# Outer taps of six convolution pairs per group moved from TensorE to GpSimd, with six buffers of sums

**Trace summary.** How to read it: one execution, slowest core, us unless ns; L and a number is a source line. 1 busy time by engine, 2 the same in 40 slices (tenths; PEclk the granted TensorE clock), 3 DMA queues, 4 the chain that set the end, 5 groups by cost and what they waited for, 6 DMA issues and landing times.

```text
span 1207.6 us, 24472 instructions; the slowest of 8 cores (1202.7 to 1207.6 us)
## 1 busy us (share of the span) xinstructions
PE 1077.6 (89%) x7878; PEld 753.3 (62%) x7910; DVE 968.1 (80%) x1714; ACT 763.8 (63%) x1251; POOL 152.6 (13%) x389
## 2 busy tenths in 40 slices
PE   1147677899999999999999999999999999999887
PEld 1035466676776777777676767777677676766333
DVE  3768667848889898989888888989898988878873
ACT  4456788666767667675757675767666675636630
POOL 0003820201102020202010110102020200000000
PEclk9998899899999999999999999999999999999999
DMA  8965826211211112121102121211212110011111
GB/s 281 337 226 198 277 101 214 88 36 36 71 36 50 58 36 71 36 71 36 51 21 71 36 71 36 71 36 36 71 36 71 36 36 25 12 36 49 57 65 58
DMA packets 20028, 97.90 MB, mean 81 GB/s; under 512 B 1984, under 2 KB 1984, under 8 KB 14400
## 3 DMA queue, kind: packets, MB, share of 16 engines
q1 hardware_dynamic: 19904, 96.35, 23.4%
HBM read 79.56 MB, written 16.78 MB: 80 GB/s over the span
## 4 chain that ended last, share of the span: by engine, by line
PE 77%; DVE 7%; DMA 4%; issue 4%; POOL 4%; ACT 2%; SPq 1%; DVEq 0%; POOLq 0%; ACTq 0%
PE psE L424 17%; PE psF L424 17%; PE psA L385 16%; PE psB L385 16%; PE psD L410 3%; PE psC L410 3%; DMA sb_raw<-w1r 3%; POOL sb_diag L1193 2%; DMA sb_raw<-w2r 1%; PE psG L471 1%; SPq L287 1%; PE psG L361 1%; PE psH L361 1%; DVE sb_h L775 1%; DVE sb_bst L612 1%
## 5 line engine op out<-in xcount | busy, mean ns | idle before, releaser
L424 PE MATMUL psE<-sb_w2q,sb_h 128*128 128x512 fp8e4 x1024 | 388.0, 379 | 12.3 <-ACT sb_g L1049 6.6
L424 PE MATMUL psF<-sb_w2q,sb_h 128*128 128x512 fp8e4 x1024 | 388.1, 379 | 0.0
L385 PE MATMUL psA<-sb_xqT,sb_w1q 128*128 128x256 bf16 x2048 | 251.9, 278 | 8.0 <-DVE sb_h L709 6.1
L385 PE MATMUL psB<-sb_xqT,sb_w1q 128*128 128x256 bf16 x2048 | 246.2, 274 | 11.6 <-DVE sb_h L709 11.6
L385 PEld LDWEIGHTS psA<-sb_xqT,sb_w1q 128*128 128x128 fp8e4 x2048 | 203.4, 100 | 59.0 <-issue 9.4
L385 PEld LDWEIGHTS psB<-sb_xqT,sb_w1q 128*128 128x128 fp8e4 x2048 | 200.4, 98 | 60.2 <-issue 13.6
L424 PEld LDWEIGHTS psE<-sb_w2q,sb_h 128*128 128x128 f16 x1024 | 100.1, 98 | 114.2 <-issue 17.6
L775 DVE TENSOR_TENSOR sb_h<-sb_h,sb_rb 128x1024 int16<-128x1024 f16 x128 | 156.3, 1221 | 8.5 <-ACT sb_rb L908 3.3
L424 PEld LDWEIGHTS psF<-sb_w2q,sb_h 128*128 128x128 f16 x1024 | 100.1, 98 | 96.8
L730 DVE SCALAR_TENSOR_TENSOR sb_yv<-sb_h,sb_small,sb_yv 128x256 f32<-128x256 f16 x252 | 122.0, 484 | 27.7 <-DVE sb_yv L726 1.8
L908 ACT ACTIVATE sb_yv<-sb_h,sb_small 128x256 f32<-128x256 f16 x252 | 136.1, 589 | 0.0
(11 more groups left out here) (137 smaller groups left out, 1234.3 us busy)
## 6 DMA issues: line engine op xcount, KB each, us to landing
sb_raw<-w2r SPq DMA_DIRECT2D x26, 1024.0 KB, 6.4
sb_xin<-x SPq DMA_DIRECT2D x16, 1024.0 KB, 5.3
sb_raw<-w1r SPq DMA_DIRECT2D x16, 1024.0 KB, 24.4
sb_xres<-x SPq DMA_DIRECT2D x32, 512.0 KB, 4.1
out<-sb_g SPq DMA_DIRECT2D x32, 512.0 KB, 2.9
sb_wide<-wide SPq DMA_DIRECT2D x1, 1536.0 KB, 14.5
sb_small<-small SPq DMA_DIRECT2D x1, 385.5 KB, 15.7
```

The lines of the kernel that those rows point to most:

```text
L385: mm = t.matmul(out=psAB[m % 2][:, cc * 256:(cc + 1) * 256], lhsT=w1q[:, 2 * m + cc, dk, :], rhs=xqT[p % 2][:, dk, :], start=(dk == 0), st ...
L424: mm = t.matmul(out=bank[:, 0:512], lhsT=ring[i % 3][:, c, 2 + tl * 128: 130 + tl * 128], rhs=w2q[:, c, o:o + 512], start=(c == 0), stop=( ...
```

**Starting point.**

| what | value |
|---|---|
| time, median of 3 (lowest to highest) | 1209.31 us (1209.09 to 1209.67) |
| the profiled execution: own time, span of its slowest core | 1209.13 us, 1207.6 us |
| TensorE (PE) busy | 1077.6 us, 89% |
| VectorE (DVE) busy | 968.1 us, 80% |
| ScalarE (ACT) busy | 763.8 us, 63% |
| GpSimd (POOL) busy | 152.6 us, 13% |
| engines on the chain that ended last | PE 77%, DVE 7%, DMA 4%, issue 4%, POOL 4%, ACT 2% |

**Computes.**

```python
s = attention(xn)                      # linear attention with decay, rank 128
h = bit_linear(xn, w1)                 # 1024 -> 4096, x to 8 bits by row, w to -1, 0, 1
h = depthwise_conv1d(h, conv_w, conv_b)  # along the sequence: 3 taps per channel, padding 1
h = silu(h)
out = x + s * silu(bit_linear(h, w2))  # 4096 -> 1024, h to 8 bits by row
```

**Patch.** From the third group on, six of the seven pairs that TensorE still convolved (0, 4, 6, 8, 10, 14) are taken off it; pair 7 stays. For the six, ScalarE does the centre tap as it did for VectorE's nine, and GpSimd does the outer taps: four multiplications of 128x256 f16 into float32 scratch, one addition of 128x512 within the scratch, and one addition of 128x512 into the sum. VectorE's nine pairs are as before. The buffers of sums grow from four to six, and two scratch buffers lie behind them; all are where the diagonal weights of the moved pairs were.

```diff
@@ -44,10 +44,12 @@
 
 V_STEPS = {1: (1, 2), 2: (1, 2), 3: (1, 1), 5: (1, 2), 9: (1, 2), 11: (1, 2),
            12: (2, 2), 13: (2, 2), 15: (1, 1)}
-NYV = 4
-T_PAIRS = [n for n in range(NP) if n not in V_PAIRS]
+P_PAIRS = [0, 4, 6, 8, 10, 14]
+NYV = 6
+Y_PAIRS = sorted(V_PAIRS + P_PAIRS)
+T_PAIRS = [n for n in range(NP) if n not in Y_PAIRS]
 FULL = 2
-DIAG = T_PAIRS + V_PAIRS
+DIAG = T_PAIRS + Y_PAIRS
 
 
 def pe_index(i, n):
@@ -69,8 +71,18 @@
     return len(V_PAIRS) * (i - FULL) + V_PAIRS.index(n)
 
 
-def v_pair(q):
-    return FULL + q // len(V_PAIRS), V_PAIRS[q % len(V_PAIRS)]
+def p_index(i, n):
+
+    return len(P_PAIRS) * (i - FULL) + P_PAIRS.index(n)
+
+
+def y_index(i, n):
+
+    return len(Y_PAIRS) * (i - FULL) + Y_PAIRS.index(n)
+
+
+def y_pair(q):
+    return FULL + q // len(Y_PAIRS), Y_PAIRS[q % len(Y_PAIRS)]
 
 
 def on_pe(i, n):
@@ -155,6 +167,9 @@
     yv_at = diag_at + len(T_PAIRS) * 6 * 128 * 2
     yv = [at("yv%d" % i, [128, 2, GT], F32, yv_at + 8 * GT * i)
           for i in range(NYV)]
+    tap = [at("tap%d" % i, [128, 2, GT], F32, yv_at + 8 * GT * (NYV + i))
+           for i in range(2)]
+    assert yv_at + 8 * GT * (NYV + 2) <= diag_at + 8192 * 3
     w2q_at = top
     w2q = sbuf("w2q", [128, HC, D], F8)
     q_at = top
@@ -219,7 +234,7 @@
     psCD = [ps["C"], ps["D"]]
     psE, psF, psG, psH = ps["E"], ps["F"], ps["G"], ps["H"]
 
-    names = ["yc", "yd", "yw", "const", "xl", "xr", "st",
+    names = ["yc", "yd", "yw", "tp", "tsum", "pd", "const", "xl", "xr", "st",
              "vs", "cst", "sum1", "ab1", "w1m", "w1q", "w2m", "w2q", "bn", "xq",
              "dgs", "hev", "amd", "dgr", "qm", "hq", "qf", "att", "su", "sx",
              "fin", "acc",
@@ -393,11 +408,11 @@
                 return
             j = DIAG.index(n)
             q = pe_index(i, n)
-            if n == 0:
+            if n == (0 if i < FULL else T_PAIRS[0]):
                 t.wait_ge(S["rh"], i + 1)
                 if i == 2:
                     t.wait_ge(S["re2"], 1)
-            if n % 2 == 0:
+            if n % 2 == 0 or not on_pe(i, n - 1):
                 t.wait_ge(S["lh"], 8 * i + n // 2 + 1)
             if i == 0:
                 t.wait_ge(S["dg"], n + 1)
@@ -716,9 +731,10 @@
 
             q = v_index(i, n)
             c = 2 * n + cc
-            y = yv[q % NYV][:, cc, :]
+            yq = y_index(i, n)
+            y = yv[yq % NYV][:, cc, :]
             if cc == 0:
-                v.wait_ge(S["yc"], q + 1)
+                v.wait_ge(S["yc"], yq + 1)
                 v.wait_ge(S["rh"], min(i + 1, NG))
                 if i == 2:
                     v.wait_ge(S["re2"], 1)
@@ -880,7 +896,8 @@
                         state(e, 0)
                 for back in (2, 1):
                     u = k0 - back
-                    if 0 <= u < 16 * NG and not on_pe(u // 16, u % 16):
+                    if (0 <= u < 16 * NG and not on_pe(u // 16, u % 16)
+                            and u % 16 in V_PAIRS):
                         for cc in range(2):
                             if V_STEPS[u % 16][cc] == back:
                                 conv_v(u // 16, u % 16, cc)
@@ -981,8 +998,11 @@
             if n == 0:
                 s.wait_ge(S["rh"], min(i + 2, NG))
             if not on_pe(i, n):
-                q = v_index(i, n)
-                s.wait_ge(S["yd"], q + 1)
+                q = y_index(i, n)
+                if n in P_PAIRS:
+                    s.wait_ge(S["pd"], p_index(i, n) + 1)
+                else:
+                    s.wait_ge(S["yd"], v_index(i, n) + 1)
                 s.activation(out=ring[i % 3][:, 2 * n:2 * n + 2, 2:GT + 2],
                              in_=yv[q % NYV][:, :, :],
                              func=AF.Silu).then_inc(S["sil"], 1)
@@ -998,14 +1018,14 @@
 
         def center(i, n):
 
-            q = v_index(i, n)
+            q = y_index(i, n)
             s.wait_ge(S["hev"], 16 * i + n + 1)
             if q < NYV:
 
-                over = V_PAIRS[(8 * GT * (q + 1) - 1) // 1536]
+                over = Y_PAIRS[(8 * GT * (q + 1) - 1) // 1536]
                 s.wait_ge(S["pcv"], pe_index(FULL - 1, over) + 1)
             else:
-                pi, pn = v_pair(q - NYV)
+                pi, pn = y_pair(q - NYV)
                 s.wait_ge(S["sil"], 16 * pi + pn + 1)
             for cc in range(2):
                 c = 2 * n + cc
@@ -1178,6 +1198,40 @@
                 gp.tensor_copy(out=ring[i % 3][:, cs, 1],
                                in_=ring[(i + 1) % 3][:, cs, GT + 1]).then_inc(S["lh"], 1)
 
+        def conv_p(i, n):
+
+            q = p_index(i, n)
+            if q == 0:
+
+                over = Y_PAIRS[(8 * GT * (NYV + 2) - 1) // 1536]
+                gp.wait_ge(S["pcv"], pe_index(FULL - 1, over) + 1)
+            else:
+                gp.wait_ge(S["pd"], q)
+            gp.wait_ge(S["yc"], y_index(i, n) + 1)
+            gp.wait_ge(S["rh"], min(i + 1, NG))
+            if i == 2:
+                gp.wait_ge(S["re2"], 1)
+            gp.wait_ge(S["lh"], 8 * i + n // 2 + 1)
+            for side in range(2):
+                for cc in range(2):
+                    c = 2 * n + cc
+                    o = 1 + 2 * side
+                    inst = gp.tensor_scalar(
+                        out=tap[side][:, cc, :],
+                        in0=ring[i % 3][:, c, o:o + GT],
+                        scalar1=convw[:, 3 * c + 2 * side:3 * c + 2 * side + 1],
+                        scalar2=None, op0=ALU.mult)
+            inst.then_inc(S["tp"], 1)
+            gp.wait_ge(S["tp"], q + 1)
+            gp.tensor_tensor(out=tap[0][:, :, :], in0=tap[0][:, :, :],
+                             in1=tap[1][:, :, :],
+                             op=ALU.add).then_inc(S["tsum"], 1)
+            gp.wait_ge(S["tsum"], q + 1)
+            y = yv[y_index(i, n) % NYV]
+            gp.tensor_tensor(out=y[:, :, :], in0=y[:, :, :],
+                             in1=tap[0][:, :, :],
+                             op=ALU.add).then_inc(S["pd"], 1)
+
         for p in phases:
             if p == -1:
                 gp.wait_ge(S["cst"], 2)
@@ -1198,6 +1252,9 @@
                             op=ALU.mult).then_inc(S["dg"], 1)
                 if 1 <= p <= NG and m % 2 == 1:
                     left_edge(p - 1, m // 2)
+                u = 16 * (p - 1) + m - 1
+                if (16 * FULL <= u < 16 * NG and u % 16 in P_PAIRS):
+                    conv_p(u // 16, u % 16)
                 if m == 7 and 0 <= p + 2 < NG:
                     newton(p + 2)
                 if p == 2 and m == 8:
```

**Outcome.** The kernel now needs 11.8% more time.

The changed kernel takes 1352.08 us (median of 4; 1351.14 to 1352.43), against 1209.49 us of the kernel before on the same chip: a ratio of 1.118, 95% interval 1.116 to 1.120. It is 143 us slower. Times are medians of all executions, which would move by at most 0.5 us without those that ran slower on one die at a lower granted clock; the kernel with the tap multiplications alone has a single undisturbed execution, and its time is that one.

A forecast was written before the change was run, and what follows sets the result against it. The prediction took VectorE, held up by GpSimd, to bound the kernel: 70 us a group against 64, 14 x 6 or 84 us lost, with TensorE's gain unseen. It forecast 1288 us, range 1225 to 1350.

The forecast's parts named there:

- The sum behind it: VectorE's need of 70 us a group against 64 now, over 14 groups: 14 x 6 is 84 us lost.
- TensorE is relieved by 55 us, and that gain is not seen: On TensorE, 36 convolution matmuls fewer save 4.0 us a group, 55 over 14 groups; VectorE's longer need hides it.
- The rival of about 1165 us: GpSimd slips into VectorE's evictions and idle time, VectorE loses at most 4 us a group, TensorE sets pace; faster: 0.11.
- The engines hold each other up for whole instructions: Between GpSimd and VectorE: a two-column operation takes 1.18 us on GpSimd, 0.74 on VectorE, ending with the other's instruction.
- A pair costs GpSimd 3.4 us, six are 20 us a group: GpSimd's new work: additions of 512 columns about 1.0 us each, taps of 256 0.35 us each.
- Two thirds of GpSimd's time, 13 to 14 us a group, hold VectorE up, which then needs 69 us a group: About a third of GpSimd's 20 us falls beside VectorE's evictions, statistics and idle time; the rest lengthens VectorE's 55.5 us.
- GpSimd's own chain hides mostly behind VectorE: GpSimd's stretched chain, with the norms between pairs 6 and 8, delays ScalarE's activations somewhat, mostly unseen; no size given.
- 1 us of waiting a group: On VectorE: its waits raise its need from some 69 us a group to 70.

**Why the prediction was right in direction and too low in size.**

The forecast was 1288 us (1225 to 1350), slower with a chance of 0.87; measured were 1352.1 us, 2 us outside the range. The sum behind it, 84 us lost, gives 1209 + 84 = 1293 us.

The main cause of the outcome: GpSimd's two-input additions hold VectorE up for whole instructions. With the additions as GpSimd's only new work the kernel took 1294.2 us, 111 us more than the 1183.0 us with none of it, and VectorE was busy for 1092.9 us instead of 967.5 with the same instructions. The whole change shows the same growth, 121.7 us over the kernel before. The rest of the 169 us that GpSimd's work costs is 28 us for the tap multiplications alone (1210.6 us) and 30 us that appear only when both stand in GpSimd's list. Point by point:

- **TensorE is relieved by 55 us, and that gain is not seen.** The second half was right: TensorE's share of the chain went from 77% to 23%. The relief was over-stated: with none of GpSimd's work the kernel took 1183.0 us, 27 us below before and not 55: VectorE was the next limit, with 25% of the chain that ended last against 7%. The rival of about 1165 us was thus out of reach whatever GpSimd did.
- **The engines hold each other up for whole instructions.** Right for the additions, and the cause of the outcome: two VectorE taps of 0.48 us took 1.56 and 1.30 us beside two additions. Wrong for the tap multiplications, for which the prediction had no row: GpSimd's builds of the diagonal weights, beside which it saw VectorE held, have two inputs. With the tap multiplications alone VectorE's busy time rose by 22 us in all and the kernel took 1210.6 us. Held up in the changed kernel were not only VectorE's operations with two SBUF inputs: its casts and two-column operations, with one, took 31 us of the 121.7. The Trainium skill ("SBUF — State Buffer", section "Who interferes with whom") says that a VectorE instruction with two SBUF inputs contends with a GpSimd instruction that reads SBUF, and that the shared ports are an exclusive lock. The traces agree for GpSimd's two-input additions (VectorE's taps of 0.48 us took 1.56 and 1.30) and do not agree for its one-input multiplications (two taps begun beside them took 0.48 each); the measurement decides.
- **A pair costs GpSimd 3.4 us, six are 20 us a group.** This term was mis-sized. An addition of 512 columns was put at 1.0 us and took 1.34 and 1.61 (at the shortest 1.26); a tap of 256 was put at 0.35 us and took 1.16 (at the shortest 0.92). A pair took 7.6 us, a group 45. The tap was taken to be far cheaper per column than the diagonal build's 1.9 ns; it was dearer, 3.6 ns.
- **Two thirds of GpSimd's time, 13 to 14 us a group, hold VectorE up, which then needs 69 us a group.** Two errors against each other. The hold-up was 121.7 / 14 = 8.7 us a group, a fifth of GpSimd's 45 us, since the taps, the larger part, hardly count. VectorE was busy for 65.1 us a group, over eight groups in the middle, against 56.7 before. (A group of the kernel before takes 65.0 us and not the 64 that the prediction read from a stretch of 128 us; this changes little.)
- **GpSimd's own chain hides mostly behind VectorE.** This step failed, and it is what put the time above the forecast. The prediction left VectorE 1 us of waiting a group; VectorE was idle for 10.5 us of a group that took 75.6 instead of 70. In one group the changed kernel's chain of work that ended last runs through GpSimd for 25 us: first pair 6, then the refinement of the norms (sb_cols), then pair 8. L1219 are a pair's four tap multiplications, L1226 and L1231 its two additions; "issue" at 757.01 is the second addition, standing behind VectorE's multiplication (start, length, what):

```profile
750.45 4.80 POOL sb_tap L1219 x4
755.39 1.42 POOL sb_tap L1226
757.01 1.96 issue
...
759.48 0.73 POOL sb_cols L1159
...
760.70 0.98 POOL sb_cols L1164
761.82 1.00 POOL sb_cols L1157
...
766.49 5.19 POOL sb_tap L1219 x4
771.82 1.27 POOL sb_tap L1226
773.23 2.06 POOL sb_yv L1231
775.91 1.23 ACT sb_xnb L925
```

That limit is real by itself: with the additions replaced by multiplications of one input, GpSimd was as long at work (784.6 us), VectorE was busy for only 1014.9 us, and the kernel still took 1313.5. But the largest wait in the list, ScalarE's 253 us for GpSimd's sums, was worth only 13 us: with GpSimd's work on constant data and nothing waiting for it the kernel took 1339.1. In the changed kernel VectorE also waited 34 us for the edge copies in GpSimd's list, and ScalarE 38 us for the norms (4 before). With one-input forms on constant data, where nothing waits for the sums and these two waits remain (55 and 39 us), the kernel took 1272.7 us, 90 over the 1183.0, of which 53 are VectorE's longer busy time and 36 its longer idle time. What each of the two waits is worth was not measured by itself.

**What to carry to other kernels.**

Before work goes to GpSimd beside a VectorE that is 87% busy, count how many inputs each of GpSimd's operations has: its additions of two SBUF tensors cost VectorE 0.75 us apiece here (125 us for 168), its tap multiplications with one input 0.07 (22 us for 336). Time one instance of the very form: the estimate of a tap, 0.35 us, was off by a factor of three, and the rate of the diagonal builds would have given 0.49 against 1.16. And look at what else stands in that engine's list: small duties like edge copies and norms become late with it, and a busy share of 58% does not show it.

**What the runs showed of the hardware.**

- GpSimd's one-input multiplication of 128x256, f16 to f32, takes 0.92 us at the shortest (3.6 ns a column), and one of 128x512, f32 to f32, 1.49 us (2.9 ns); its addition of two 128x512 f32 tensors takes 1.26 us (2.5 ns), all with their fixed part in the quotient. At the same 512 columns of f32 the operation with one input was the slower one. The Trainium skill ("GPSIMD Engine Reference", section "4.1 Engine selection") calls GpSimd about twice as slow as VectorE for two inputs and roughly at line rate for one; the trace agrees for two inputs (VectorE's f32 addition of 128x1024 takes 1.23 us, 1.2 ns a column), and does not bear out the line rate for one.
- GpSimd's tap multiplications themselves stretch beside VectorE, from 0.92 to a mean of 1.16 us, while VectorE's operations beside them keep nearly their time. Why the one-input form lets VectorE through was not isolated.
- VectorE's casts, which read a single SBUF tensor, were held up too: at most 1.30 us in the changed kernel and 1.41 with the additions alone, against at most 0.58 with the tap multiplications alone and 0.55 before.
- TensorE's mean granted clock was 0.954 to 0.960 on the eight cores, against 0.986 to 0.988 before, with TensorE idle more of the time. In the changed kernel's trace TensorE stood idle for 4.0 us up to 777.55, for ScalarE, which had waited 6.7 us for a sum of GpSimd; from 777 to 783 us it was granted 0.50, the lower of its two levels (1.2 GHz). The rows of windows:

```profile
776.00:784.00 8.00, 6.45 (x30) 3.71 (x31) 6.79 (x9) 7.08 (x12) 7.71 (x6) 0.57 0.01 4
777.00:783.00 6.00, 5.45 (x22) 2.90 (x23) 5.44 (x7) 5.91 (x11) 5.71 (x6) 0.50 0.02 5
```

One product of 16 matmuls takes 2.45 us in that stretch's chain and 1.75 elsewhere, and each of the eight matmuls ahead of it 0.43 and 0.22. So late work costs TensorE a second time, by an estimated 2.4 us in this group (0.7 + 8 x 0.21); the sum over the run was not measured.
